# Attention scores formed in one orientation, probabilities turned by DMA, and one third of the high halves moved from ScalarE to VectorE

**Profiler page.** How to read it: one execution, slowest core, us unless ns; L and a number is a source line. 1 busy time by engine, 2 the same in 40 slices (tenths; PEclk the granted TensorE clock), 3 DMA queues, 4 the chain that set the end, 5 groups by cost and what they waited for, 6 DMA issues and landing times.

```text
span 1202.6 us, 28060 instructions
## 1 busy us (share of the span) xinstructions
PE 1130.7 (94%) x12229; PEld 547.2 (46%) x12229; DVE 837.2 (70%) x1201; ACT 573.9 (48%) x620; POOL 632.0 (53%) x551
## 2 busy tenths in 40 slices
PE   5849999999999999999999999999999999999978
PEld 2424444444444444444444444444444444444433
DVE  6876676677757777567776777676775777657753
ACT  5645542455524555445444555245553454445531
POOL 3436555467543567345564655436763456535541
PEclk9879999999999999999999999999999999999998
DMA  9300010000200001000100001010010000000001
GB/s 361 138 11 2 1 45 28 37 1 2 62 18 29 2 24 49 27 11 1 54 19 36 2 1 54 19 37 2 2 63 27 19 2 28 28 36 2 1 19 53
DMA packets 18268, 40.64 MB, mean 34 GB/s; under 512 B 2272, under 2 KB 2272, under 8 KB 18144
## 3 DMA queue, kind: packets, MB, share of 16 engines
q1 hardware_dynamic: 18144, 38.82, 9.3%
HBM read 30.42 MB, written 8.39 MB: 32 GB/s over the span
## 4 chain that ended last, share of the span: by engine, by line
PE 69%; POOL 17%; ACT 5%; DVE 4%; issue 3%; DMA 2%; SPq 0%; POOLq 0%; ACTq 0%; DVEq 0%
PE ps_f L558 11%; PE ps_f L570 10%; PE ps_a L431 8%; PE ps_f L584 8%; PE ps_f L601 7%; PE ps_a L448 6%; POOL x_cos L941 5%; PE ps_s L466 4%; PE ps_s L494 4%; PE ps_s L471 3%; POOL hT L966 3%; PE ps_a L518 3%; POOL x_sin L936 3%; POOL probs L953 2%; ACT probs L861 2%
## 5 line engine op out<-in xcount | busy, mean ns | idle before, releaser
L738 DVE TENSOR_TENSOR probs<-probs,p_hi 128x2048 f16<-128x2048 f32 (+1 forms) x96 | 210.3, 2192 | 59.6 <-ACT p_hi L866 59.1
L725 DVE TENSOR_REDUCE top<-ps_s 128x4 f32<-128x2048 f32 (+3 forms) x128 | 187.4, 1484 | 32.0 <-PE ps_s L471 31.9
L966 POOL TENSOR_TENSOR hT<-inner,hT 128x512 f16<-128x512 f32 x88 | 111.1, 1265 | 164.5 <-ACT hT L886 164.5
L861 ACT ACTIVATE probs<-ps_s,smalls 128x2048 f32<-128x2048 f32 (+1 forms) x96 | 160.7, 1674 | 60.6 <-PE ps_s L499 60.6
L431 PE MATMUL ps_a<-xT,w_all 128*128 128x512 f16 x768 | 176.9, 382 | 1.4 <-DVE xT L698 1.4
L866 ACT ACTIVATE p_hi<-probs 128x2048 f16<-128x2048 f32 (+1 forms) x96 | 155.5, 1622 | 32.3 <-POOL probs L953 31.1
L936 POOL TENSOR_TENSOR x_sin<-x_sin,rope_s 128x512 f32<-128x512 f32 x64 | 100.9, 1576 | 133.3 <-DVE x_sin L715 132.8
L558 PE MATMUL ps_f<-xT,w_all 128*128 128x512 f16 x704 | 168.3, 382 | 2.4 <-DVE inner L757 2.4
L570 PE MATMUL ps_f<-xT,w_all 128*128 128x512 f16 x704 | 166.8, 380 | 0.0
L584 PE MATMUL ps_f<-w_all,hT 128*128 128x512 f16 x640 | 149.8, 383 | 11.5 <-POOL hT L966 11.5
L953 POOL TENSOR_SCALAR_AFFINE_SELECT probs<-probs 128x512 f32<-128x512 f32 x128 | 102.3, 811 | 69.7 <-ACT probs L861 69.1
(11 more groups left out here) (90 smaller groups left out, 1524.7 us busy)
## 6 DMA issues: line engine op xcount, KB each, us to landing
w_all<-w_dram SPq DMA_DIRECT2D x23, 512.0 KB, 12.9
hT<-x_dram SPq DMA_DIRECT2D x34, 256.0 KB, 2.6
y_dram<-hT SPq DMA_DIRECT2D x32, 256.0 KB, 2.0
x_in<-x_dram SPq DMA_DIRECT2D x30, 256.0 KB, 2.9
w_all<-w_dram SPq DMA_DIRECT2D x2, 256.0 KB, 5.0
rope_s<-rope_dram SPq DMA_DIRECT2D x1, 512.0 KB, 5.9
aT<-w_dram SPq DMA_DIRECT2D x1, 256.0 KB, 13.8
w_all<-down_s_dram SPq DMA_DIRECT2D x1, 256.0 KB, 3.6
```

The lines of the kernel that those rows point to most:

```text
L725: last = nc.vector.tensor_reduce(top[:, i, :], ps_s[:, :, at:at + (i + 1) * P], AX.X, ALU.max)
L738: nc.vector.tensor_tensor(p_lo_s[r], probs[r][:, :, :], p_hi_s[r][:, :, :], ALU.subtract).then_inc(p_lo, 1)
L861: nc.scalar.activation(probs[r][:, :, :], ps_s[:, :, 0:T_WIDTH[r]], ACT.Exp, bias=p_shift[:, :], scale=SCORE).then_inc(exp_done, 1)
L966: nc.gpsimd.tensor_tensor(hT[:, :, LO, c, :], inner[:, c % 2, :].rearrange("p (t q) -> p t q", t=TILES), hT[:, :, HI, c, :], ALU.subtract) ...
```

**Timings so far.**

| what | value |
|---|---|
| median of 3 runs (lowest, highest) | 1203.15 us (1201.21, 1206.26) |
| the profiled execution's own time, its span | 1204.32 us, 1202.6 us |
| mean granted TensorE clock | 0.984 |
| TensorE matmul busy | 1130.7 us, 94% |
| VectorE busy | 837.2 us, 70% |
| ScalarE busy | 573.9 us, 48% |
| GpSimd busy | 632.0 us, 53% |
| moved by DMA | 40.64 MB, 34 GB/s |

**Task.**

```python
# x: (8, 512, 512) f32; 16 heads of 32; inner width 1408
xn = layernorm(x)                                  # over the last axis, eps 1e-5
q, k, v = split(xn @ Wqkv.T)                       # per head, then rotary position on q and k
scores = einsum('bhqd,bhkd->bhqk', q, k) / sqrt(32)
attn = softmax(scores + causal_mask, axis=-1)
out = einsum('bhqk,bhkd->bhqd', attn, v)           # (8, 512, 512) after the heads are joined
g, u = (xn @ gate_w.T) * gate_s, (xn @ up_w.T) * up_s     # gate_w, up_w, down_w are in {-1, 0, 1}
y = x + out @ WO.T + ((silu(g) * u) @ down_w.T) * down_s
```

**Patch.** The scores are formed once, with queries on the partitions, and the second formation, the turning of the maxima, the matmuls that subtract them, GpSimd's masking and the matmuls with `pick` are gone. ScalarE takes the exponential of each head and block of queries by itself (16 instructions for a group where there were 3), with minus the row's maximum as bias, and sums the row in the same instruction. VectorE inverts the sums. The high halves, now normalised, are formed by ScalarE in rounds 0 and 2 and by VectorE in round 1; the low halves by VectorE, both in one instruction for each head and block. Two transposing DMAs for each round (one of each half, 128 x 2048 or 128 x 1024 f16, issued by SyncE) then put keys on the partitions. The matmuls with the values move 128 columns each. `ps_a` has one PSUM bank where it had two; the other one holds the values' result. The buffers of the probabilities are shared by the rounds where each round had its own. The low halves of the attention result move from GpSimd to VectorE. All written orders are new.

In the diff the new orders and the lines that only follow a renamed buffer are left out, as are blank lines.

```diff
-A_OUT = A_SCALE / QKV_SCALE
+A_OUT = A_SCALE / (QKV_SCALE * P_SCALE)
...
-S_ROUNDS = (((3, 0),), ((2, 0), (0, 3 * P)), ((1, 0),))
-T_ROUNDS = (((0, 0),), ((1, 0), (3, 3 * P)), ((2, 0),))
-T_WIDTH = (4 * P, 4 * P, 2 * P)
+ROUNDS = (((3, 0),), ((2, 0), (0, 3 * P)), ((1, 0),))
+WIDTH = (4 * P, 4 * P, 2 * P)
+
+SLOT = {3: 0, 2: 1, 0: 2, 1: 3}
+SLOTS = (slice(0, 1), slice(1, 3), slice(3, 4))
+
+BLOCKS = (slice(3, 4), slice(0, 3, 2), slice(1, 2))
+VALUES_AT = {3: 0, 2: 1, 0: 0, 1: 0}
...
-        probs = [sb(f"probs{r}", [P, GH, T_WIDTH[r]], F32) for r in range(3)]
-        p_hi_s = [sb(f"p_hi{r}", [P, GH, T_WIDTH[r]], F16) for r in range(3)]
-        p_lo_s = [probs[r][:, :, :].bitcast(F16)[:, :, 0:T_WIDTH[r]] for r in range(3)]
-        spread = sb("spread", [P, SEQ], F32)
-        lo_squares = spread[:, :].bitcast(BF16)[:, 0:P]
+        shift_p = sb("shift_p", [P, TILES, GH], F32)
+        sums = sb("sums", [P, TILES, GH], F32)
+        inverse = sb("inverse", [P, TILES, GH], F32)
+        probs = sb("probs", [P, GH, 4 * P], F32)
+        p_halves = [sb("p_hi_s", [P, GH * 4 * P], F16), sb("p_lo_s", [P, GH * 4 * P], F16)]
+        pT = sb("pT", [P, 2, 2, GH * TILES, P], F16)
...
         ps_s = pb("ps_s", [P, GH, 512], F32)
-        ps_a = [pb("ps_a0", [P, 512], F32), pb("ps_a1", [P, 512], F32)]
+        ps_a = pb("ps_a", [P, 512], F32)
+        ps_v = pb("ps_v", [P, 2, P], F32)
         ps_f = [pb("ps_f0", [P, 512], F32), pb("ps_f1", [P, 512], F32)]
...
+            def turn_p(a, r, part):
+                n = 3 * a + r
+                sp.wait_ge((p_hi, p_lo)[part], 2 * n + 2)
+
+                sp.wait_ge(valued, max(n - 1, 0))
+                sp.dma_start_transpose(pT[:, n % 2, part, 0:GH * WIDTH[r] // P, :],
+                                       p_halves[part][:, 0:GH * WIDTH[r]]).then_inc(p_turned[part], 16)
+
...
             def project_qk(a, which):
                 b, g = divmod(a, GROUPS)
-                if g == 0:
+                if which:
+                    pe.wait_ge(swapped, 2 * a + 1)
+                elif g == 0:
                     pe.wait_ge(xT_lo, (b + 1) * TILES)
                 elif g == 1:
-                    pe.wait_ge(v_lo, b * TILES + which + 3)
+                    pe.wait_ge(v_lo, (b + 1) * TILES)
+                else:
+                    pe.wait_ge(swapped, 2 * a)
                 if b == 0:
                     pe.wait_ge(w_lo, NUMBER[f"p{g}" if g else ("q0", "k0")[which]] + 1)
-                pe.wait_ge((attended, inv_done)[which], max(a - 1, 0))
...
-            def turn_max(a):
-                pe.wait_ge(m_lo, a + 1)
-                into = ps_s[:, 0, :].bitcast(BF16)
-                for i in range(TILES):
-                    last = nc.tensor.transpose(into[:, i * P:(i + 1) * P], m[:, i, :, :].rearrange("p h d -> p (h d)"),
-                                               ident_b[:, :])
-                last.then_inc(m_turned, 1)
-
-            def scores_t(a, r):
-                par = a % 2
-                if r == 0:
-                    pe.wait_ge(mT_done, a + 1)
-                else:
-                    pe.wait_ge(exp_done, 3 * a + r)
-                for n, (j, at) in enumerate(T_ROUNDS[r]):
-                    width = (TILES - j) * P
-                    for qp, kp in TERMS:
-                        for h in range(GH):
-                            rows = slice(h * HD, (h + 1) * HD)
-                            nc.tensor.matmul(ps_s[:, h, at:at + width], qkT[rows, par, 1, kp, j * P:(j + 1) * P],
-                                             qkT[rows, par, 0, qp, j * P:SEQ], start=(n == 0 and (qp, kp) == TERMS[0]),
-                                             stop=False, skip_group_check=True)
-                    for h in range(GH):
-                        rows = slice(h * HD, (h + 1) * HD)
-                        last = nc.tensor.matmul(ps_s[:, h, at:at + width], minus[rows, :],
-                                                mT[rows, j:TILES, :].rearrange("p i q -> p (i q)"), start=False, stop=True,
-                                                skip_group_check=True)
-                last.then_inc(t_scored, 1)
-
             def values(a, r):
                 b, g = divmod(a, GROUPS)
-                pe.wait_ge(p_lo, 3 * a + r + 1)
+                n = 3 * a + r
+                for part in (HI, LO):
+                    pe.wait_ge(p_turned[part], 16 * (n + 1))
                 if r == 0:
                     pe.wait_ge(v_lo, (b + 1) * TILES)
 
-                    pe.wait_ge(swapped, 2 * min(a + 2, BATCH * GROUPS))
-                    pe.wait_ge(attended, a)
-                    pe.wait_ge(inv_done, a)
-                p_s = (p_hi_s[r], p_lo_s[r])
-                for j, at in T_ROUNDS[r]:
-                    width = (TILES - j) * P
-                    for pp, vp in TERMS:
-                        for h in range(GH):
-                            nc.tensor.matmul(ps_a[0][h * HD:(h + 1) * HD, j * P:SEQ],
-                                             v[:, vp, j, g * P + h * HD:g * P + (h + 1) * HD],
-                                             p_s[pp][:, h, at:at + width], start=(r == 0 and (pp, vp) == TERMS[0]),
-                                             stop=(r == 2 and (pp, vp) == TERMS[-1]), skip_group_check=True)
-                    for i in range(j, TILES):
-                        for pp in (HI, LO):
+                pe.wait_ge(aT_lo, n)
+                for i, at in ROUNDS[r]:
+                    for j in range(i + 1):
+                        for pp, vp in TERMS:
                             for h in range(GH):
-                                last = nc.tensor.matmul(ps_a[1][h * HD:(h + 1) * HD, 0:P],
-                                                        pick[:, TILES - 1 - i:TILES - 1 - i + HD],
-                                                        p_s[pp][:, h, at + (i - j) * P:at + (i - j + 1) * P],
-                                                        start=(j == 0 and i == 0 and pp == HI),
-                                                        stop=(r == 2 and i == TILES - 1 and pp == LO),
-                                                        skip_group_check=True)
+                                last = nc.tensor.matmul(ps_v[h * HD:(h + 1) * HD, VALUES_AT[i], :],
+                                                        v[:, vp, j, g * P + h * HD:g * P + (h + 1) * HD],
+                                                        pT[:, n % 2, pp, (h * WIDTH[r] + at) // P + j, :],
+                                                        start=((i, at) == ROUNDS[r][0] and j == 0 and (pp, vp) == TERMS[0]),
+                                                        stop=(j == i and (pp, vp) == TERMS[-1]), skip_group_check=True)
                 last.then_inc(valued, 1)
...
             def maxima(a, r):
-                dve.wait_ge(scored, 3 * a + r + 1)
-                for i, at in S_ROUNDS[r]:
-                    last = nc.vector.tensor_reduce(top[:, i, :], ps_s[:, :, at:at + (i + 1) * P], AX.X, ALU.max)
+                n = 3 * a + r
+                dve.wait_ge(scored, n + 1)
+                for i, at in ROUNDS[r]:
+                    last = nc.vector.tensor_reduce(top[:, SLOT[i], :], ps_s[:, :, at:at + (i + 1) * P], AX.X, ALU.max)
                 last.then_inc(max_done, 1)
-
-            def split_max(a):
-                dve.wait_ge(max_done, 3 * a + 3)
-                dve.wait_ge(m_turned, a)
-
-                nc.vector.tensor_tensor(m[:, :, :, 0], top[:, :, :], m[:, :, :, 2], ALU.add).then_inc(m_hi, 1)
-                dve.wait_ge(m_hi, a + 1)
-                nc.vector.tensor_tensor(m[:, :, :, 1], top[:, :, :], m[:, :, :, 0], ALU.subtract).then_inc(m_lo, 1)
-
-            def split_p(a, r):
-                dve.wait_ge(p_hi, 3 * a + r + 1)
-                nc.vector.tensor_tensor(p_lo_s[r], probs[r][:, :, :], p_hi_s[r][:, :, :],
-                                        ALU.subtract).then_inc(p_lo, 1)
-
-            def norm(a):
-                dve.wait_ge(valued, 3 * a + 3)
-                dve.wait_ge(aT_lo, a)
-                if a == 0:
-                    dve.wait_ge(lo_turned, 1)
-                nc.vector.reciprocal(spread[:, 0:P], ps_a[1][:, 0:P]).then_inc(inv_done, 1)
-                dve.wait_ge(inv_done, a + 1)
-                for i in reversed(range(TILES)):
-                    nc.vector.stream_shuffle(spread[:, i * P:(i + 1) * P], spread[:, 0:P],
-                                             [i] * HD).then_inc(inv_spread, 1)
-                dve.wait_ge(inv_spread, TILES * (a + 1))
-                nc.vector.scalar_tensor_tensor(spread[:, :], ps_a[0][:, :], A_OUT, spread[:, :], ALU.mult,
-                                               ALU.mult).then_inc(attended, 1)
+                dve.wait_ge(max_done, n + 1)
+                nc.vector.tensor_scalar(shift_p[:, SLOTS[r], :], top[:, SLOTS[r], :], -SCORE, None,
+                                        ALU.mult).then_inc(shift_done, 1)
+
```

(136 more changed lines are left out.)

251 lines of the change are left out of this document (125 added, 126 removed).

**After the run.** Change in run time: +3.3%.

The kernel after takes 1243.18 us (median of 4 runs, 1239.99 to 1243.49) against 1202.72 us of the kernel before (1201.21 to 1206.26). The ratio is 1.0326, with a 95% interval of 1.0298 to 1.0355: slower by 3.3%. The profiled execution took 1242.92 us.

A forecast was written before the change was run, and what follows sets the result against it. TensorE was taken to bound the kernel; after the change TensorE (118 us per sequence) and VectorE (near 115), with some 10% waiting, give about 128 us, times eight, plus some 45 us start and end: 1070 us (1015 to 1150).

The forecast's parts named there:

- VectorE gains "about +90 us net": VectorE's busy time: low halves, high halves of round 1 and tiny operations, less broadcasting of inverses, add about 90 us net.
- The low halves, forecast at 240 us: VectorE's low halves of the probabilities: 210.3 us before, estimated at 240 us once cut into 512 pieces.
- "Any other engine's work costs nothing while it stays below" TensorE: Whole kernel: TensorE, busy 141.5 of 145 us, binds; other engines' work is free while they stay less busy.
- TensorE's busy time changes by "about -179 us": TensorE: 218.8 us of matmuls removed, 40 us come back in value matmuls; about 23 us less per sequence.
- "both wait some 10% of the time.": TensorE and VectorE, at 115 to 118 us per sequence, each wait some 10%, giving about 128 us per sequence.
- ScalarE stays below 85 us of a sequence: ScalarE: its added instruction starts should leave it busy below 85 us of each sequence, from 71.0 before.
- the strongest rival, slow transposing DMAs: 192 serial transposes: over 7.5 us per 512 KB makes the kernel slower, about 1440 us at 9; slower overall 0.12.

**Why the prediction of a faster kernel was wrong.**

The prediction said 1070 us (1015 to 1150), faster; the change made the kernel 3.3% slower, 1243.18 against 1202.72 us.

**The main cause.** The change shifts work from TensorE to VectorE and cuts it into short instructions on SBUF, and these are held up by GpSimd's. VectorE was busy 1026.0 us instead of 837.2, and the chain that ended last runs through it for 41% of the span, where it was 4%. Of its busy time about 118 us (25 before; estimates, count times difference of means) is time in which an instruction of 0.3 to 0.7 us stood beside one of GpSimd's and took 0.7 to 1.1 us. GpSimd's rotary steps, its low halves of q and k, its addition of x and six of eleven of its low halves of the inner layer were then cut to a few columns, which leaves part of the result out. The changed kernel took 1147.58 us, 95.6 us less, and VectorE's busy time fell to 933.0 us; the kernel before gained only 25.1 us by the same cut. So with this cut in both kernels the changed one is 2.7% faster (1147.58 against 1179.49 us), and without it 3.3% slower. Putting 75.9 us of VectorE's time back, by repeated instructions and with GpSimd still cut, cost 51.4 us. The collisions turn the sign, but they are not the whole miss: with most of them gone the changed kernel is still 78 us above the 1070 forecast.

By the Trainium skill (SBUF — State Buffer, Who interferes with whom) an instruction of VectorE with two inputs in SBUF contends with one of GpSimd that reads SBUF, and one in a two-port mode contends too; whoever issues first has the shared ports for the whole instruction, and the other is blocked. The trace agrees. For 128 columns the low halves (two inputs) took 340 ns alone and 930 ns beside GpSimd, and the high halves (one input) 274 and 853 ns. It also shows the loser change. In the kernel before, with low halves of 1.2 and 2.3 us on VectorE, GpSimd's rotary steps and its low half of q and k took 1279 ns alone and 1995 ns beside them; in the changed kernel they took 1276 and 1299 ns. Over all its instructions GpSimd lost about 101 us before and 22 after, VectorE 25 and 118. The change did not create the collisions; it handed their cost from GpSimd, busy for 53% of the span, to VectorE, busy for 83% of it. How much of this comes from the shorter pieces (768 where there were 96 long ones) and how much from the new order was not tried apart.

**Step: VectorE gains "about +90 us net".** This is the step that failed first: it gained 189. Without the collisions as estimated above it gained 96 (908 against 812 us), so the work itself was sized well and the term that was left out is the collisions. With GpSimd cut in both kernels the gain was 118.6 us (933.0 against 814.4). The low halves, forecast at 240 us from the 210.3 us of 96 long instructions, were busy 311.9. On a long one a collision added 8% (2,482 against 2,293 ns at 2048 columns, the latter a single instruction); on a piece of 128 columns it triples the time. The forecast priced the pieces' length and not their exposure.

**Step: "Any other engine's work costs nothing while it stays below" TensorE.** This failed. With GpSimd cut, VectorE went from 933.0 to 1008.9 us and stayed below TensorE's 1040.7, and each microsecond of it still cost 0.68 us of time.

**Step: TensorE's busy time changes by "about -179 us".** This failed too; it lost 76.8. Matmuls that fill a quarter of the array overlap in the trace, four starting every 56 ns, so two groups that alternate count the same time twice. The two groups of sums, shown at 51.0 us each, are together busy for this long (the stretch, its length, then TensorE's busy time and its weight loads'):

```profile
0.00:1203.00 1203.00, 57.99 (x2560) 47.54 (x2560) 0.98 0.10 34
```

That is 58.0 us and not 102. Counted by how far each matmul moved the engine's end forward, the removed work comes to 127 us (65.5 for the second scores, 35.9 for the sums, 17.9 for the maxima's subtraction, 7.7 for their turning), and the values went from 61.3 to 68.1, so the net is -120 us. Taking one of the two groups of sums out of the kernel before freed 18.5 us of busy time and 7.6 us of time. The Trainium skill (Trainium Kernel Development and Optimization, Performance Expectations) warns that matmul busy time is a bad metric for how close a kernel is to roofline, because matmuls are pipelined; the trace shows it misleading here too, with 51.0 us on the row against 18.5 us when the group is gone.

The rest of the miss, 43 us, is mostly the clock. The mean granted clock fell from 0.984 to 0.951: TensorE was busy for 104.5 us at the lower of its two levels (1.2 GHz), in 29 short stretches, where it was 26.2 us before. There its matmuls of 512 columns started every 427 ns, and elsewhere every 216 ns. At half the rate this costs 52 us against 13, an estimate. The untouched projection of v shows it; before, then after:

```profile
L448 PE MATMUL ps_a<-w_all,xT 128*128 128x512 f16 x384 | 86.6, 379 | 1.5 <-DVE x_sin L715 1.5
```

```profile
L478 PE MATMUL ps_a<-w_all,xT 128*128 128x512 f16 x384 | 100.5, 418 | 31.1 <-DVE x_sin L701 20.5 <-DVE v L705 10.4
```

The short spells at the lower level come after TensorE has stood waiting. Two stretches of the kernel after, one behind the other (length, then busy us of TensorE, its weight loads, VectorE, ScalarE and GpSimd, then clock, DMA share and GB/s), and TensorE's timeline in the second and later:

```profile
632.00:636.00 4.00, 0.74 (x48) 0.56 (x41) 4.00 (x7) 0.87 (x2) 2.78 (x2) 1.00 0.34 66
636.00:640.00 4.00, 3.41 (x10) 1.32 (x11) 0.75 (x2) 0.00 (x0) 2.52 (x2) 0.57 0.35 66
```

```profile
636.59 4.13 PE L478 MATMUL ps_a<-w_all,xT 128*128 128x512 f16 x12 [3.85 <-DVE x_sin L701]
...
648.94 2.75 PE L478 MATMUL ps_a<-w_all,xT 128*128 128x512 f16 x12
```

TensorE was busy 0.74 of 4 us while VectorE was busy throughout, for the most part with four low halves that took 4.49 us beside GpSimd and take 1.67 alone. Then the granted clock was 0.57 (1 is 2.4 GHz and 0.5 is 1.2 GHz, so most of the stretch was at the lower level), and twelve matmuls took 4.13 us that take 2.75 at full clock. The run that put VectorE's time back points the same way: nothing else was changed, and the mean granted clock fell from 0.973 to 0.962.

**Step: "both wait some 10% of the time."** This was too low: TensorE waited 15% and VectorE 17% of the span. 1053.9 and 1026.0 busy us on two engines that feed each other in written orders gave a span of 1241.1 us. With GpSimd cut, 1021.3 and 933.0 busy us gave one of 1146.3.

**Step: ScalarE stays below 85 us of a sequence.** Right: 80.35 us in a stretch of 150, and 3% of the chain that ended last. Of its 660.7 us, 104.8 are 512 readings of the accumulator for the rows' sums, 205 ns each.

**Step: the strongest rival, slow transposing DMAs.** The kernel did turn out slower, as this rival has it, but not by its mechanism. The 192 transposes hold nearly nobody up (us in all, times), and the last line is their time from issue to landing:

```profile
  PEld ps_v L516: 15.3, 9
  PE ps_v L516: 8.8, 4
  DVE p_lo_s L744: 6.5, 9
...
DMA to landing us min/median/max: 3.0/4.3/6.6
```

4.3 us is under the 7.5 us at which they would have bound the kernel, and cutting each to one block of 128 x 128 gave 14.8 of the 40.5 us that the change cost.

**The second part of the change.** Moving the one third of the high halves back to ScalarE gave 23.7 us (1219.45 us). VectorE was the wrong engine to load: these 256 instructions took 124.1 us of its busy time, about 54 of them collisions, and 98.7 us of ScalarE's, which had been busy 53% of the span. They are not the whole reason, as the rest of the change, in the order tried, is still 1.2% slower than the kernel before.

What stays open: about 32 of the 95.6 us that the cut of GpSimd's work gave are not VectorE's time by the ratio measured. The kernel before gained 25 us by the same cut, with GpSimd's share of the chain that ended last falling from 17% to 2%. In the kernel after that share was 2% already, so whether the same 25 us are in its gain is not shown. The ratio itself, 0.68, was measured on repeated instructions and not on collisions. That the clock falls because TensorE waits for VectorE is read from the trace and from the run above, and was not tested by itself.

**What to carry to other kernels.**

Price a piece of VectorE's work on SBUF twice, alone and beside GpSimd: where the other engine's instructions are longer than the pieces, a hit cost a piece some 0.4 to 0.6 us here in the mean of most sizes, which is more than a piece of 128 columns takes alone (0.27 to 0.34 us), and cutting one long operation into many makes many that can be hit. Ask also which of the two engines pays for a collision now, and whether the change hands the cost to the busier one. Never add the busy times of TensorE's groups whose small matmuls alternate; ask for the line's busy time in one answer, or take one group out and measure. Before moving work from a saturated engine to one that is 70% busy, compare what the two are left with: if both come near the new time, the orders between them take what was won.

**What the runs showed of the hardware.**

- A `tensor_scalar` of 128 columns from f32 to f16 in SBUF took 274 ns alone and 853 ns with a GpSimd `tensor_tensor` of 128 x 512 (1.2 to 1.5 us) beside it; `scalar_tensor_tensor` 340 and 930. ScalarE's instructions showed no such thing: its exponential of 512 columns took 684 ns without and 689 ns with GpSimd at work. Nor did VectorE's from PSUM: the product with the rotary cosine took 679 ns with and without.
- The same collision costs the other side when VectorE's instruction is the long one: GpSimd's `tensor_tensor` of 128 x 512 took 1279 ns alone and 1995 ns beside a VectorE `tensor_tensor` of 128 x 1024 or 2048, and 1299 ns beside pieces of 128 to 512 columns.
- A transposing DMA of 512 KB landed 4.3 us after its issue, one of 256 KB 3.1 to 3.3 us, one of 32 KB 2.2 to 2.3 us (medians). The shortest landings of the first two are 1.22 us apart, which is some 210 GB/s for the 262,144 bytes between them, an estimate. The Trainium skill (Advanced Engine Details and Errata, X-Bar Transpose) expects 350 to 400 GB/s; here the measurement decides.
- A row sum taken along with ScalarE's exponential shows in the trace as an instruction of its own, of 205 ns for each.
